# A graph attention kernel: a small fill on POOL behind each gather of the attention loop

### Which function is being tuned?

```python
h = jnp.einsum('nf,fhd->nhd', x, W)             # 6250 x 8 heads x 32
a_src = jnp.sum(h * att_src, axis=-1)
a_dst = jnp.sum(h * att_dst, axis=-1)
e = jax.nn.leaky_relu(a_src[src] + a_dst[dst], NEG_SLOPE)
e_max = jax.ops.segment_max(e, dst, num_segments=N)
e_exp = jnp.exp(e - e_max[dst])
denom = jax.ops.segment_sum(e_exp, dst, num_segments=N)
alpha = e_exp / (denom[dst] + 1e-16)
msg = h[src] * alpha[:, :, None]
out = jax.ops.segment_sum(msg, dst, num_segments=N)
return jax.nn.relu(out.reshape(N, -1) + bias)
...
```

### Which lines change?

POOL has a new buffer of 128 x 64 floats in its memory. After every gather of the loop it writes zeros into it. The write counts up a semaphore of its own, and ahead of each write POOL waits until the write before it is done. Nothing reads the buffer.

```diff
+    sd = k.sem("gat_gather_spaced")
...
+        space = k.sb(ctx, "gat_gather_space", [P, 64])
...
                     pool.indirect_dma_start(
                         out=g[:, b, t, :], out_offset=None, in_=T.h[:, :],
                         in_offset=bass.IndirectOffsetOnAxis(ap=idx[:, b, t:t + 1], axis=0)).then_inc(ga[b], 16)
+                    until(pool, sd, n * TILES + t)
+                    pool.nop(nofuse=True)
+                    pool.memset(space[:, :], 0.0).then_inc(sd, 1)
```

### What does the profiler show before the change?

The page is one execution under the profiler, slowest core; times in us unless marked ns, Lnnn a source line. Parts: engine busy times, 40 slices in busy tenths (PEclk is TensorE's granted clock), DMA queues, the critical chain, the costliest instruction groups (busy, mean ns, idle before and its releaser), DMA issues. The chain is left out here.

```text
span 6253.1 us, 87173 instructions
## 1 busy us (share of the span) xinstructions
PE 4438.9 (71%) x27330; PEld 3154.6 (50%) x27331; DVE 3442.4 (55%) x7230; ACT 1651.5 (26%) x2860; POOL 2235.5 (36%) x2208
## 2 busy tenths in 40 slices
PE   1644666667677667666648995188898898977993
PEld 1432444444444444444436885155555555556782
DVE  5943544554454545554684114787787787853014
ACT  0122222222222222222221224333333333321211
POOL 1805665666556655665302441400000000011220
PEclk9985667666666666666758998599999999967997
DMA  4464555555555554555323665244444444422333
GB/s 96 90 228 121 138 133 133 132 139 134 132 130 139 136 132 130 141 135 132 96 70 119 207 208 160 76 79 80 70 81 79 71 82 79 80 89 87 126 105 107
DMA packets 962997, 735.11 MB, mean 118 GB/s; under 512 B 719230, under 2 KB 848182, under 8 KB 960727
## 3 DMA queue, kind: packets, MB, share of 16 engines
q1 hardware_dynamic: 858631, 441.86, 28.7%
q0 software_dynamic: 104144, 289.95, 17.2%
HBM read 484.24 MB, written 93.26 MB: 92 GB/s over the span
## 5 line engine op out<-in xcount | busy, mean ns | idle before, releaser
L1102 POOL DMA_INDIRECT gat_rows<-h_rows,gat_sources x1664 | 1575.9, 947 | 1034.6 <-issue 499.8
L1340 PE MATMUL gat_sum_ps<-gat_rows,gat_onehot 128*128 128x265 f32 x3328 | 1380.6, 572 | 433.3 <-issue 252.2
L1340 PEld LDWEIGHTS gat_sum_ps<-gat_rows,gat_onehot 128*128 128x128 f32 x3328 | 900.5, 285 | 696.8 <-issue 489.2
L1734 ACT CAST gnn_z<-build_ps 128x392 bf16<-128x392 f32 x992 | 474.6, 485 | 961.2 <-PE build_ps L1749 959.6
L1676 DVE TENSOR_TENSOR onehot_low<-dense_codes,dense_iota_bf 128x2048 bf16<-128x2048 bf16 x496 | 604.4, 1219 | 0.4
L1781 PE MATMUL front_ps<-x_res_wide,front_rows 128*128 128x448 bf16 x2604 | 576.0, 359 | 0.0
L1759 PE MATMUL back_ps<-zb_pieces,gnn_z 128*128 128x384 bf16 x3038 | 573.5, 329 | 0.0
L1749 PE MATMUL build_ps<-onehot_high,onehot_low 128*128 128x49 bf16 x7936 | 367.9, 188 | 258.1 <-DVE onehot_high L1676 143.8
L1749 PEld LDWEIGHTS build_ps<-onehot_high,onehot_low 128*128 128x128 bf16 x7936 | 342.8, 98 | 402.9 <-issue 244.7
L1655 POOL DMA_INDIRECT front_rows<-zf_piece_rows,vrow_nodes x62 | 64.1, 1034 | 1343.9 <-PE front_ps L1781 1333.7
L1252 DVE TENSOR_TENSOR x_res_wide<-x_res_wide,gat_sum_ps 128x265 f32 x832 | 355.7, 428 | 270.6 <-DMA part_rows<-gnn_part_rows,unit_part_int 83.4
(11 more groups left out here) (361 smaller groups left out, 5444.3 us busy)
## 6 DMA issues: line engine op xcount, KB each, us to landing
moe_w<-in_L_ffn_W SPq DMA_DIRECT2D x112, 512.0 KB
gat_targets<-gat_step_targets SPq DMA_DIRECT2D x104, 512.0 KB
moe_w<-in_L_ffn_w SPq DMA_DIRECT2D x32, 1024.0 KB
gat_rows<-h_rows,gat_sources POOLq DMA_INDIRECT x1664
moe_taken<-moe_rows_out SPq DMA_DIRECT2D x21, 896.0 KB, 11.0
moe_rows_out<-gat_slot_zeros SPq DMA_DIRECT2D x36, 512.0 KB
gat_flags<-gat_tile_flags SPq DMA_DIRECT2D x104, 128.0 KB
normal_rows<-moe_xn_all SPq DMA_DIRECT2D x14, 896.0 KB, 4.0
```

What stands on the lines that cost most here:

```text
L1102: pool.indirect_dma_start(out=g[:, b, t, :], out_offset=None, in_=T.h[:, :], in_offset=bass.IndirectOffsetOnAxis(ap=idx[:, b, t:t + 1], ax ...
L1340: last = pe.matmul(po[:, s % BANKS, 0:W], o[:, b, s * SUB + t, :], g[:, b, s * SUB + t, :], start=t == 0, stop=t == SUB - 1)
L1734: nc.scalar.copy(AT[:, k % 2, :, CHUNK * c:CHUNK * (c + 1)], pb[:, c % 2, 0:CHUNK * NT].rearrange("p (u h) -> p h u", u=CHUNK)).then_inc(a ...
```

### How fast was the old version?

| | |
|---|---|
| time, median of 3 (lowest, highest) | 6267.6 us (6262.67, 6267.61) |
| profiled execution, its own time | 6254.92 us |
| its span | 6253.1 us |
| PE busy | 4438.9 us (71%) |
| DVE busy | 3442.4 us (55%) |
| POOL busy | 2235.5 us (36%) |
| ACT busy | 1651.5 us (26%) |
| first and last start of a gather of this loop | 458.8 and 3065.8 us |
| gathers | 1664, 940/946/1132 ns (least, median, most) |
| granted PE clock, 1500 to 1700 us | 0.67 of full speed |
| busy share of the DMA engines there | 0.51 |

### Did it help?

The edit cost 0.69% of the run time.

The changed kernel took 6302.5 us (median of 10 runs, 6289.4 to 6312.5), the kernel before 6260.6 us (10 runs, 6243.3 to 6267.6). The ratio is 1.0069, 95% interval [1.0058, 1.0079]: 0.7% slower, about 42 us.

A forecast was written before the change was run, and what follows sets the result against it. The prediction took POOL's gather trains to bound the attention loop: 4.8 us added less 1.3 us absorbed, 3.5 us x 104 = 364 us, about 300 us after the first batches; 6267.6 + 300 = 6570 us, range 6260 to 6820 us.

The forecast's parts named there:

- POOL's train of gathers sets the pace and the gap behind it isn't slack: Attention loop: 16 gathers on POOL last about 20.0 us of a 25.1 us batch; a longer train delays the next.
- The other engines are released by the end of the train: Attention loop: ACT's first pass starts 3.2 or 2.9 us after a train's last descriptor work, POOL 1 to 2.4 us later.
- The fill, the no-op and the wait widen each space by 0.30 us, 4.8 us a batch: Behind each gather on POOL: fill about 0.15 us, with no-op, wait and issue 0.30 us; 16 make 4.8 us a batch.
- 1.3 us of the gap come back since TensorE gets further in a longer train: Gap behind each train: it absorbs 1.3 us of the added 4.8 us, leaving 3.5 us a batch.
- The wait is a small term of the space's width: Behind each gather on POOL: the wait was counted within the 0.30 us estimated for fill, no-op, wait and issue.
- The rival: Attention loop: spaces let crowded-out transfers through, POOL alone sets 23.2 us a batch, about 6070 us; chance of faster 0.2.

### Why was the prediction right or wrong?

| behind each gather | time against before | train, gap (us) |
|---|---|---|
| nothing (the kernel before) | 1 | 19.95, 5.09 |
| nothing, 15 gathers in a batch | 0.9764 | 18.48, 5.30 |
| nothing, one fill of 1024 columns behind the 16th | 1.0007 | 20.02, 5.29 |
| a no-op | 1.0002 | 19.95, 5.07 |
| wait and count, no fill | 1.0143 | 20.02, 6.12 |
| wait, count, fill of 16 columns | 1.0100 | 20.12, 5.54 |
| wait, count, fill of 64 (the change) | 1.0069, again 1.0081 | 20.41, 5.10 |
| wait, count, fill of 128 | 0.9987 | 21.29, 3.76 |
| wait, count, fill of 256 | 0.9999 | 22.85, 2.61 |
| fill of 64, wait and count once a batch | 0.9956 | 20.36, 4.45 |

(Train: first gather's start to last gather's end of a batch. Gap: from there to the next train. Means over 92 batches of one execution; executions are on different chips, so differences under about 0.2 us say little, except between the no-op, the last row and the repeated change (20.37 and 5.13 us), which are of one chip. Time ratios have intervals of about 0.001 to 0.002 to either side.)

**The main cause of the measured 0.7%** is what the change puts on POOL behind every gather around the fill: the wait for a semaphore, the register operation that computes the wait's value, and the count. With the same fills (each into columns of its own) and a single wait and count for each batch of 16 the kernel took 6227.2 us, with one of each behind every gather 6307.8 us on the same chip: 80.6 us. In a batch they cost 5.13 - 4.45 = 0.68 us, all in the gap, none in the train; that is 71 us in 104 batches. The two profiled executions are 94 us apart, and 24 us of that lie in the start of the loop, ahead of the fifth train, for which no cause was found. With wait and count and no fill at all the kernel lost 1.43%, again with the train as it was and the gap 1.0 us longer. The fills work the other way: they lengthen the train by 0.41 us and shorten the gap by 0.64 us (5.09 to 4.45), and with one wait a batch brought 0.44%. Put together, 0.41 + 0.68 - 0.64 = 0.45 us a batch is 47 us in 104 batches, for 42 us measured. That the gap looked untouched was two effects of opposite sign.

Point by point:

- *POOL's train of gathers sets the pace and the gap behind it isn't slack.* Right. With 15 gathers in a batch in place of 16 the train was 1.47 us shorter, the gap stayed at 5.30 us, and the kernel took 149 us less.
- *The other engines are released by the end of the train.* Right for spaces as narrow as those of the change: ACT's first pass over the targets started behind the train in all of 92 batches, 3.2 us behind the last gather's end before, 2.9 us with the change, and 3.2 us with 15 gathers, so it moves with the train's end. The Trainium skill (Perfetto Trace Analysis, section DMA Instruction — SWDGE (GPSIMD)) says that such an instruction's recorded end is the end of the descriptor generation and not of the data's movement; the trace agrees, as from 1542.5 to 1545 us, with the last gather ended at 1542.85 us, the DMA engines were still 30% busy, all of it in the queue of the gathers.
- *The fill, the no-op and the wait widen each space by 0.30 us, 4.8 us a batch.* This is the step that failed. The pitch, from the start of one gather to that of the next, went from 1.251 to 1.278 us, 0.03 us. The fill, sized at 0.15 us, took 0.168 us and was sized well. But it runs in the 0.30 us that lay between two gathers anyway: with the 0.155 us of idle time behind it it makes 0.32 us, just more than that. The forecast added the fill to the gap between gathers, where it had to be compared with it. The train grew by 0.46 us and not by 4.8 us; the measured 42 us are a seventh of the 300 us forecast.
- *1.3 us of the gap come back since TensorE gets further in a longer train.* It was put as a property of the train's length. What a wider space gives back depends on the space: 0.64 us with fills of 64 columns, while with fills of 256 columns, which lengthen the train by 2.9 us, the gap fell by 2.5 us.
- *The wait is a small term of the space's width.* Wrong, and the largest miss in kind: wait and count aren't in the width at all, their cost lies in the gap, and it decides the sign. The kernel with them and no fill had the old pitch (1.251 us) and lost 1.43%. So that the kernel got slower, as forecast, was luck: the wider spaces, which were the forecast's reason, made it faster when they came with one wait a batch, and the cost that outweighed them is one that it had put elsewhere.
- *The rival: the gathers crowd out other transfers, the spaces let these through, and the kernel gets faster.* It was given 6070 us and a chance of 0.2. That spaces let through what the train holds up is shown; that it is transfers that are held up is not. With fills of 256 columns ACT's first pass lay inside the train in 72 of 92 batches; with fills of 64 columns and one wait a batch the kernel was 0.44% faster. It is worth less than was put, since what it opens is paid with a longer train.

How wait and count cost the time was not shown, only where. POOL isn't slow to start: from the semaphore of TensorE's sums to the first gather it is 0.74 us (median) before and 0.75 us with wait and count alone. In the trace TensorE gets less done during a train: 56.0 matmuls before, 54.0 with wait and count alone, 55.5 with the change, 56.6 with the fills and one wait a batch (means over the 92 batches). As POOL's next train waits for TensorE's last sums, the fewer are done when the train ends the longer is the gap; over the batches of one execution the two go together with a correlation of -0.84 before and -0.95 with wait and count alone.

The granted TensorE clock moves too and was not held fixed. Averaged over the 92 gaps it was 0.65 of full speed before, 0.59 with the change repeated, 0.76 with the fills and one wait a batch, and 0.54 with wait and count alone; it goes between half (1.2 GHz) and full (2.4 GHz), and a summing matmul took 648 ns (median) at half and 387 ns at full. Over the batches the gap and this clock go together with -0.70 before, but with -0.02 with wait and count alone, where the gap is longest. So a part of the 0.68 us can be the clock's; whether it is a cause of the longer gap or follows from it stays open.

Whether it is the wait, the count or the register operation was not tried apart. The Trainium skill (Advanced Engine Details and Errata, section DMA Bandwidth Details) has, among its figures on DMA, about one cycle as the overhead of a semaphore increment on this chip. No run here shows whether that holds for a count on POOL. What is measured is wait, count and register operation together: 0.68 us for 16 of them.

### What carries over to other kernels?

An instruction put between two others of one engine can fall into the issue gap that is there already: compare it with the gap, don't add it. Here a fill of 129 ns widened the pitch of the gathers by 0.006 us and one of 168 ns by 0.027 us. When an instruction is put in only to space others, give it no wait and count of its own at each step; separate columns and one wait for the whole group took 80.6 us less here than a wait at each. A control such as a bare no-op counts as one only if it left a record in the trace. And when a profile after shows a part unchanged, that may be two effects that cancel: do one part of the change alone before you name a cause.

### What did the runs show of the hardware?

TensorE's results reach the other engines late while POOL issues gathers back to back. In the kernel before, the last matmul of the destination terms (L1348) was recorded as ended 8.6 to 13.2 us (median 10.1, 76 batches) before its semaphore moved (with 15 gathers in a batch the median was 8.8 us), and then the semaphores of the matmuls behind it moved within half a microsecond, about 3 us after the last gather had ended (3.12 and 2.80 us in the two batches from 1500 to 1546 us). The recorded ends of matmuls are modelled, so the trace can't say whether it was the matmuls or their semaphores that stood still; the waiting engines did stand still, as ACT's 7 to 8 us of idle time ahead of its first pass show. With spaces of 0.30 us or 0.32 us between gathers none of these releases fell inside a train, with 0.38 us none either but they came 1.0 us sooner behind it, and with 0.49 us most fell inside. What is shared between the two engines was not found.
